# Another order of the calls behind the loop of a fused attention and feed-forward kernel

### Which function is being tuned?

```python
def _L0_attn_ref(x, Wq, Wkv, Wo, bo):
    q = (x @ Wq) ...; k, v = halves of x @ Wkv        # to heads
    s = jnp.einsum('bhid,bhjd->bhij', q * scale, k)
    gm = jax.lax.stop_gradient(jnp.max(s, axis=-1, keepdims=True))
    p = jnp.where(causal_mask, 0.0, jnp.exp(s - gm))
    num = jnp.einsum('bhij,bhjd->bhid', p, v)
    out = num / (jnp.sum(p, axis=-1, keepdims=True) + EPS)
    return out @ Wo + bo

def _L0_ffn_ref(x, W_r, W_k, W_v, mu_r, mu_k):
    x_prev = jnp.concatenate([jnp.zeros((B, 1, C), x.dtype), x[:, :-1, :]], axis=1)
    xr = mu_r * x + (1.0 - mu_r) * x_prev
    xk = mu_k * x + (1.0 - mu_k) * x_prev
    r = jax.nn.sigmoid(jnp.einsum('btc,dc->btd', xr, W_r))
    k_act = jnp.square(jax.nn.relu(jnp.einsum('btc,dc->btd', xk, W_k)))
    return r * jnp.einsum('btc,dc->btd', k_act, W_v)

x = _layernorm(x + _L0_attn_ref(x, ...), axis=-1)
x = _layernorm(x + _L0_ffn_ref(x, ...), axis=-1)
```

### What does the change do?

On TensorE, VectorE, ScalarE and GpSimd the calls behind the loop stand in another order; none is added or left out. GpSimd's `add_out` also waits, for pairs 30 and 31, until its own add for the same half of the pair before is done. The loop's own calls keep their order.

```diff
--- before.py
+++ after.py
@@ -501,6 +501,8 @@
                 b = p // PAIRS
                 cols = y[:, b * N + c * HALF:b * N + (c + 1) * HALF]
                 pool.wait_ge(s_outc, p + 1 + (c if p == LAST else 0))
+                if p >= LAST - 1:
+                    pool.wait_ge(s_yadd[c], p)
                 pool.tensor_tensor(cols, cols, ot[:, p % 2, c * HALF:(c + 1) * HALF], ALU.add).then_inc(s_yadd[c], 1)
 
             def add_gated(b, c):
@@ -551,17 +553,17 @@
                 mask(k, 6, 0)
             mask(LAST, 6, 1)
             mask(LAST, 7, 0)
+            norm(LAST - 1, 1)
             mask(LAST, 7, 1)
             add_out(LAST - 2, 1)
-            norm(LAST - 1, 1)
             add_out(LAST - 1, 0)
+            square(0, 0)
+            square(0, 1)
+            norm(LAST, 0)
             add_out(LAST - 1, 1)
-            square(0, 0)
-            norm(LAST, 0)
-            square(0, 1)
-            square(1, 0)
             add_gated(0, 0)
             add_out(LAST, 0)
+            square(1, 0)
             add_gated(0, 1)
             norm(LAST, 1)
             square(1, 1)
@@ -781,60 +783,60 @@
                 exp_of(k, 4, 0)
                 exp_of(k, 4, 1)
                 exp_of(k, 5, 0)
+            exp_of(LAST, 5, 1)
+            exp_of(LAST, 6, 0)
+            take_values(LAST - 1, 1)
             take_values(LAST, 0)
-            exp_of(LAST, 5, 1)
-            take_values(LAST - 1, 1)
-            exp_of(LAST, 6, 0)
+            deviations(0, 0)
             exp_of(LAST, 6, 1)
+            take_values(LAST - 1, 2)
+            first_norm(0)
+            act.wait_ge(s_qklo, 4 * LAST)
             exp_of(LAST, 7, 0)
             exp_of(LAST, 7, 1)
-            take_values(LAST - 1, 2)
-            act.wait_ge(s_qklo, 4 * LAST)
-            deviations(0, 0)
-            take_last_sums(0)
-            deviations(1, 0)
-            first_norm(0)
             take_tokens(0, 0)
             take_tokens(0, 1)
+            take_last_sums(0)
             take_previous(0)
             take_out(LAST - 1)
+            take_last_sums(1)
+            deviations(1, 0)
             first_norm(1)
-            take_last_sums(1)
             take_tokens(1, 0)
+            take_values(LAST, 1)
+            take_tokens(1, 1)
+            take_previous(1)
+            deviations(2, 0)
             gate_of(0, 0)
             gate_of(0, 1)
-            take_tokens(1, 1)
-            take_previous(1)
             take_last_out(0)
-            deviations(2, 0)
-            take_values(LAST, 1)
             first_norm(2)
+            take_tokens(2, 0)
+            take_values(LAST, 2)
+            gate_of(1, 0)
+            take_tokens(2, 1)
+            take_previous(2)
+            take_last_out(1)
+            gate_of(1, 1)
             deviations(0, 1)
-            take_values(LAST, 2)
-            take_tokens(2, 0)
-            take_tokens(2, 1)
-            gate_of(1, 0)
-            take_last_out(1)
-            take_previous(2)
-            gate_of(1, 1)
-            second_norm(0, 0, 0, 4)
+            second_norm(0, 1, 4, 8)
             deviations(3, 0)
             first_norm(3)
             take_tokens(3, 0)
-            second_norm(0, 1, 4, 8)
             take_tokens(3, 1)
             take_previous(3)
             deviations(1, 1)
             gate_of(2, 0)
             gate_of(2, 1)
-            second_norm(1, 0, 0, 4)
             second_norm(1, 1, 4, 8)
+            second_norm(0, 0, 0, 4)
             gate_of(3, 0)
             gate_of(3, 1)
             deviations(2, 1)
+            second_norm(1, 0, 0, 4)
             second_norm(2, 0, 0, 4)
+            deviations(3, 1, 0)
             second_norm(2, 1, 4, 8)
-            deviations(3, 1, 0)
             deviations(3, 1, 1)
             second_norm(3, 0, 0, 4)
             second_norm(3, 1, 4, 6)
@@ -1009,43 +1011,43 @@
                 turn_tile(k, 5, 1)
                 evacuate(k, 7, 0)
 
+            factors(0, 0)
+            first_norm(0)
             evacuate(LAST, 7, 1)
             turn_tile(LAST, 6, 0)
             turn_tile(LAST, 6, 1)
-            first_moments(1)
-            factors(0, 0)
-            first_norm(0)
             recips_of(LAST)
             turn_tile(LAST, TILES - 1, 0)
+            turn_tile(LAST, TILES - 1, 1)
+            mix(0)
+            first_moments(1)
             factors(1, 0)
             first_norm(1)
-            turn_tile(LAST, TILES - 1, 1)
             relu(0, 0)
-            mix(0)
             relu(0, 1)
+            first_moments(2)
             relu(1, 0)
+            factors(2, 0)
             gated(0, 0)
-            first_moments(2)
+            first_norm(2)
             mix(1)
+            relu(1, 1)
+            gated(0, 1)
             second_moments(0, 0)
-            factors(2, 0)
-            gated(0, 1)
-            relu(1, 1)
             second_moments(0, 1)
-            first_norm(2)
+            mix(2)
+            gated(1, 0)
+            gated(1, 1)
             factors(0, 1)
-            gated(1, 0)
-            mix(2)
             first_moments(3)
             factors(3, 0)
             first_norm(3)
-            gated(1, 1)
             relu(2, 0)
+            relu(2, 1)
             second_moments(1, 0)
             second_moments(1, 1)
-            relu(2, 1)
+            factors(1, 1)
             mix(3)
-            factors(1, 1)
             relu(3, 0)
             gated(2, 0)
             gated(2, 1)
@@ -1395,41 +1397,41 @@
 
             turn_sums()
             project_out(LAST - 1, 0)
-            project_out(LAST - 1, 1)
             turn_normed(0, 0)
             turn_normed(0, 1)
+            project_out(LAST - 1, 1)
             project_k(0, 0)
             project_k(0, 1)
+            project_r(0, 0)
+            values(LAST, 1, (2,))
             turn_normed(1, 0)
+            project_r(0, 1)
             turn_normed(1, 1)
-            project_r(0, 0)
+            project_k(1, 0)
             project_v(0, 0)
-            project_k(1, 0)
-            project_r(0, 1)
+            project_v(0, 1)
             project_last_out(0)
-            values(LAST, 1, (2,))
+            project_k(1, 1)
+            turn_normed(2, 0)
+            values(LAST, 2, (3,))
             project_r(1, 0)
-            project_v(0, 1)
-            project_k(1, 1)
-            values(LAST, 2, (3,))
-            turn_normed(2, 0)
             turn_normed(2, 1)
             project_r(1, 1)
             project_last_out(1)
-            turn_half(3, 0)
             project_v(1, 0)
             project_v(1, 1)
+            turn_half(3, 0)
             turn_half(3, 1)
+            project_r(2, 0)
             project_k(2, 0)
-            project_r(2, 0)
             project_k(2, 1)
             turn_normed(3, 0)
             turn_normed(3, 1)
             project_r(2, 1)
+            project_v(2, 0)
             project_k(3, 0)
-            project_v(2, 0)
+            project_v(2, 1)
             project_k(3, 1)
-            project_v(2, 1)
             project_r(3, 0)
             project_r(3, 1)
             project_v(3, 0)
```

### Where does the old version spend its time?

How to read it: one execution, slowest core, us unless ns; L and a number is a source line. 1 busy time by engine, 2 the same in 40 slices (tenths; PEclk the granted TensorE clock), 3 DMA queues, 4 the chain that set the end, 5 groups by cost and what they waited for, 6 DMA issues and landing times. The chain is left out here.

```text
span 1033.2 us, 24811 instructions
## 1 busy us (share of the span) xinstructions
PE 967.8 (94%) x8965; PEld 691.5 (67%) x8965; DVE 907.9 (88%) x1546; ACT 704.7 (68%) x1456; POOL 585.8 (57%) x918
## 2 busy tenths in 40 slices
PE   8799999999999999999999999999999999999895
PEld 6566666666666666667666666667666766666463
DVE  5988988998898899888988989898899889889857
ACT  5677666666676666667667666766666667667667
POOL 5445665565556555656655565666556655653364
PEclk9999999999999999999999999999999999999898
DMA  6265565556556555555665456556555555565432
GB/s 171 62 144 128 133 151 135 120 121 143 134 133 141 137 127 123 134 138 132 137 154 128 112 126 145 132 133 151 139 121 122 138 136 133 137 155 130 106 73 82
DMA packets 74218, 134.24 MB, mean 130 GB/s; under 512 B 26864, under 2 KB 36848, under 8 KB 74096
## 3 DMA queue, kind: packets, MB, share of 16 engines
q1 hardware_dynamic: 73520, 132.26, 54.5%
q10 hardware_dynamic: 576, 0.39, 0.1%
HBM read 21.17 MB, written 2.36 MB: 23 GB/s over the span
## 5 line engine op out<-in xcount | busy, mean ns | idle before, releaser
L881 DVE TENSOR_SCALAR_CACHE_REDUCE tile<-ps 128x1024 f32<-128x1024 f32 x512 | 599.6, 1217 | 92.5 <-PE ps L1143 91.7
L683 ACT ACTIVATE tile<-tile,neg_max 128x640 f32<-128x640 f32 (+7 forms) x512 | 393.3, 770 | 129.9 <-POOL tile L489 129.8
L1143 PE MATMUL ps<-ks,qs 64*128 64x512 f32 x3072 | 399.3, 398 | 9.0 <-DVE tile L881 3.8
L1143 PEld LDWEIGHTS ps<-ks,qs 64*128 64x128 f32 x3072 | 294.9, 184 | 72.9 <-issue 30.5
L489 POOL TENSOR_SCALAR_AFFINE_SELECT tile<-tile 128x128 f32<-128x128 f32 x512 | 151.0, 295 | 301.1 <-DVE tile L881 301.0
L1256 PE MATMUL ps<-pt,vs 128*64 128x256 f32 (+1 forms) x2560 | 264.7, 361 | 0.8 <-DVE tile L881 0.5
L890 DVE STREAM_TRANSPOSE stage<-tile 128x640 f32<-128x640 f32 (+3 forms) x256 | 250.5, 1014 | 0.0
L1256 PEld LDWEIGHTS ps<-pt,vs 128*64 128x64 f32 x2560 | 173.7, 137 | 101.7 <-DVE tile L881 14.2
L1182 PE MATMUL ps<-xs,ws 64*128 64x512 f32 x744 | 119.4, 425 | 21.9 <-DVE tile L881 16.3
L497 POOL TENSOR_TENSOR ot<-ot,rb 128x512 f32<-128x512 f32 x64 | 101.6, 1588 | 54.9 <-issue 54.5
L690 ACT ACTIVATE x1t<-ps 128x1024 f32<-128x1024 f32 x31 | 31.9, 1028 | 123.6 <-PE ps L1182 123.6
(11 more groups left out here) (93 smaller groups left out, 588.0 us busy)
## 6 DMA issues: line engine op xcount, KB each, us to landing
pt<-stage SPq DMA_DIRECT2D x512, 120.0 KB, 3.3
pt<-stage SPq DMA_DIRECT2D x512, 88.0 KB, 2.1
rb<-recips SPq DMA_DIRECT2D x64, 256.0 KB, 4.1
y<-in_L_attn_x SPq DMA_DIRECT2D x3, 512.0 KB, 8.8
out<-y SPq DMA_DIRECT2D x3, 512.0 KB, 3.2
pt<-in_L_attn_Wkv SPq DMA_DIRECT2D x2, 384.0 KB, 7.0
pt<-in_L_attn_x SPq DMA_DIRECT2D x2, 256.0 KB, 4.1
wos<-in_L_attn_Wo SPq DMA_DIRECT2D x1, 512.0 KB, 7.0
```

Of the source, the lines that this page charges most:

```text
L683: act.activation(cols, cols, ACT.Exp, bias=neg_max[:, at:at + 1], scale=-1.0, accum_out=sums[:, p % 2, a, t:t + 1]).then_inc(s_exp, 1)
L881: dve.tensor_scalar(tile[:, at, :], place_for(("scores", p, t, a))[:, :], -SCALE, None, ALU.mult, ALU.min, accum_out=neg_max[:, at:at + 1] ...
L1143: ins = mm(place_for(("scores", p, t, a))[:, c * HALF:(c + 1) * HALF], qs[rows, p % 2, qh, t * P:(t + 1) * P], ks[rows, p % 2, kh, c * HAL ...
```

### How fast was the old version?

| what | value |
|---|---|
| median of 3 runs | 1035.45 us (1034.17 to 1035.52) |
| the profiled execution's own time | 1035.08 us |
| its span | 1033.2 us |
| busy share of the span, matmuls (PE) | 94% |
| VectorE (DVE) | 88% |
| ScalarE (ACT) | 68% |
| GpSimd (POOL) | 57% |
| granted TensorE clock, 960 to 970 us, 970 to 980 us, 980 to 990 us | 1.00, 0.66, 1.00 |

### What was expected?

Only the stretch behind the loop changes, mostly limited by TensorE and closed by ScalarE. Gains of 2.4 + 1.1 = 3.5 us, the rest cancelling or uncharged, gave 1032.0 us, range 1030.0 to 1035.3 us.

### What happened to the run time?

The kernel needs nearly the same time, 0.28% less.

The changed kernel takes 1032.14 us in the median (1030.62 to 1033.95, 9 runs) against 1034.92 us before (1033.86 to 1035.52, 9 runs): a ratio of 0.9972 with a 95% interval of 0.9963 to 0.9980, faster by some 2.9 us. The prediction was 1032.0 us. The profiled execution took 1032.28 us, its span is 1030.4 us (1033.2 us before). Its busy shares are those of before: matmuls 94%, VectorE 88%, ScalarE 68%, GpSimd 57%. So the busy shares do not show the gain; it has to be looked for in the waits behind the loop.

What follows compares the result with a forecast made beforehand.

Steps and rivals of the forecast that it cites:

- TensorE's output projection of pair 30 starts 2.4 us earlier: Entry behind the loop: ScalarE's copy and GpSimd's norm for pair 30 come earlier, so the projection starts 2.4 us earlier.
- TensorE's wait of 1.48 us for a square on GpSimd goes, worth 1.1 us: At 984.93 us: the wait goes with other matmuls ahead of it and both squares ahead of a norm; counted 1.1 us.
- At the end ScalarE does four normalizations more behind batch 2's root, but reaches that root earlier, and that cancels: End of the kernel: four more normalizations after the last but one root, 1.6 us, cancel against reaching it earlier.
- The extra table load for the exponential is free: First deviations' root in ScalarE's idle 2.95 us: table change to Exp, 1.28 us; last exponential about 2 us later, nothing charged.
- The strongest way to no gain: Table change, early norm of four tiles, batch 1's later root and norm delay ScalarE 2 to 4 us; TensorE waits; 1036.5 us.

### Why the prediction came out right in its sum, though its terms did not

The changed order made the kernel 2.9 us faster (ratio 0.9972, interval 0.9963 to 0.9980), and 3.5 us from 1035.45 to 1032.0 us had been forecast. The main cause is that TensorE hardly pauses where the loop ends and so keeps its clock. From the start of the output projection of pair 30 to the first feed-forward matmul took 6.04 us before and takes 3.14 us now, for the same matmuls. That is 2.90 us, more than twice what the earlier start of the projection brought, and nearly all of it is the clock: the projection and the transposes of batch 0 behind it take 3.35 us where they took 6.18 us. The forecast had no term for it. It had two terms, 2.4 us for an earlier projection and 1.1 us for a wait that goes, and held the rest to cancel. The first was too large and the second had the wrong sign, and two gains that it left out made up for them. That the sum came so near was luck. Its steps, one by one:

- **TensorE's output projection of pair 30 starts 2.4 us earlier.** The mechanism is right: ScalarE's copy ahead of the last exponentials, GpSimd's norm ahead of the last mask; with these two alone moved it started 2.65 us earlier. The size in the whole change is not: it started 1.28 us earlier. The forecast followed only the calls that were moved forward, and not the copy of the first values of pair 31, which was moved back behind two exponentials. TensorE's last scores reuse the PSUM place that this copy frees, and waited 1.15 us for it. With that one copy put back the projection started 1.24 us earlier still. It made no measurable difference to the time (ratio 0.9971), since a later wait on VectorE took the lead back.
- **The clock, which had no term.** Before, TensorE stood for 3.83 us ahead of the projection, and its granted clock was 0.51 over the 6 us from 972 us on; the projection took 4.21 us. Now the pause is 1.17 us, the clock 1.00, and the projection takes 2.26 us. That the clock does this by itself was shown on the kernel before: with 28 unused transposes in the pause and no call moved, the projection took 2.32 us, the feed-forward matmuls started 2.34 us earlier, and the time fell by 0.13% (0.04 to 0.22%), about half of the change's 0.28%. The other half takes the new order. The Trainium skill, in "TensorE: Matmul & The Clock Gate", section "What's actually happening", says that TensorE's clock has two states, 1.2 and 2.4 GHz, and falls back when the engine is idle; the two levels in this trace agree with it.
- **TensorE's wait of 1.48 us for a square on GpSimd goes, worth 1.1 us.** It went, but the step failed: between the first feed-forward matmul and the transposes of batch 3 the changed kernel takes 35.22 us, 2.23 us more than the 32.99 us of before. The forecast did not ask what GpSimd would be doing while VectorE norms batch 2. In the new order it adds and squares at that very time, and the four norms take 3.75 us instead of 1.1 us; TensorE waits 2.68 us for them, and in this profile the clock fell again (0.83 from 990 to 1000 us). By that clock the two rows behind the wait took 1.35 us more than at full clock, so without its fall the stretch would have taken 33.87 us, still 0.88 us more than before (an estimate from these rows). With GpSimd's adds held back until the norms are done, they took 1.11 us, the stretch 32.49 us (1.35 us of the difference is that clock), and the time came to a ratio of 0.9960 (0.9948 to 0.9973), by which alone it is not to be told from the changed kernel's. The Trainium skill states such a rule in "SBUF — State Buffer", section "Who interferes with whom": VectorE in a mode that uses two ports, or with two inputs in SBUF while the GpSimd instruction reads SBUF, blocks it or is blocked by it for a whole instruction. The traces agree: 3.75 against 1.11 us for one input and output in SBUF, 1.17 against 0.17 us for two inputs, and 0.69 us either way for an instruction that reads PSUM.
- **At the end ScalarE does four normalizations more behind batch 2's root, but reaches that root earlier, and that cancels.** It did not; it gained 1.00 us. From the transposes of batch 3 to the last normalization took 19.89 us before and 18.89 us now. ScalarE hardly rests there, so four norms between the two copies of that batch's tokens are paid for by all that follows, while the four norms that went behind batch 2's root fill a wait for VectorE that stood there before (0.89 us). With the first four put back between the copies, the stretch took 20.05 us and the ratio was 0.9985 (0.9976 to 0.9994).
- **The extra table load for the exponential is free.** In the changed kernel, yes: 1.28 us, in time in which ScalarE had waited for a mask; the last exponential ended at 972.2 us, near the forecast 971.4 us. The copy for the projection did not wait for it, as its matmuls came late as well. In the kernel before, with the same early root, it was not free: there ScalarE's copy came 0.39 us later than without the root, and TensorE's pause was 1.65 us, not 1.17 us.
- **The strongest way to no gain,** ScalarE late by 2 to 4 us for TensorE, did not come about; TensorE's longest new wait was for VectorE.

In sum, from the two profiles: 1.28 us from the earlier projection, 2.90 us from there to the first feed-forward matmul, nearly all of it the clock, minus 2.23 us in the middle, plus 1.00 us at the end, make 2.95 us at the last normalization.

The parts of the order that feed the projection do not do it alone. With only the copy and the norm for the projection moved, the time fell by 0.10% (0.01 to 0.19%), because TensorE then waited 2.23 us for the norm of batch 0 and lost its clock there. With that norm and its root moved too, nothing was gained (ratio 1.0000, 0.9991 to 1.0009): the clock fell behind a pause of 1.65 us, so that the projection took 3.01 us and the transposes behind it 1.97 us, the tokens' copy still stood behind the root of batch 1, and the moments of batch 1 ahead of the transposes on which a transfer, GpSimd's norm of pair 31 and TensorE hang. That is read from its trace; how much each of the moves in the middle brings was not taken apart further.

### What carries over to other kernels?

When a change in order shortens a pause of TensorE, price the matmuls behind the pause as well: if the granted clock fell there, their rows are longer than they will be (here 4.21 us and then 2.26 us). Follow the calls that the change moves back as closely as those it moves forward, down to the buffer that each one frees. And for each VectorE instruction on the path with both ends or two inputs in SBUF, look at what GpSimd will run in those microseconds; one added wait on GpSimd took 2.73 us off the tail here in its profile, 1.35 us of it by a clock that did not fall.

### What did the runs show of the hardware?

- TensorE ran faster with useless work in front: 28 transposes of 3.22 us in all, in a pause of 3.83 us, took 1.89 us off the projection behind them (4.21 to 2.32 us).
- A pause of 3.83 us was followed by a granted clock of 0.51, one of 2.23 us by 0.77 (both over 972 to 978 us). A pause of 1.65 us was enough in one profile: the projection behind it took 3.01 us where it takes 2.32 us at a clock of 1.00. Behind a pause of 2.68 us the clock fell in one profile, and behind pauses of 2.66 us it stayed at 1.00 in two others.
- The changed kernel's nine times spread over 3.3 us, those of before over 1.7 us. The changed kernel's three executions with a mean granted clock of 0.996 took 1030.62 to 1030.99 us, the six with 0.992 to 0.994 took 1030.92 to 1033.95 us. So the spread may come from whether the clock falls behind that wait; it was not tested.
- VectorE and GpSimd hold each other up even for very small instructions: one of 128x8 elements took 1.17 us instead of 0.17 us, ending with GpSimd's add. GpSimd loses as well: an add of 1.26 us took 2.15 us beside VectorE's mix.
